# Convolution of the first group on VectorE, another order of units in the last stage, and an end on three engines

**Profile.** The page is one execution under the profiler, slowest core; times in us unless marked ns, Lnnn a source line. Parts: engine busy times, 40 slices in busy tenths (PEclk is TensorE's granted clock), DMA queues, the critical chain, the costliest instruction groups (busy, mean ns, idle before and its releaser), DMA issues.

```text
span 375.3 us, 6088 instructions; the slowest of 8 cores (372.6 to 375.3 us)
## 1 busy us (share of the span) xinstructions
PE 350.3 (93%) x2067; PEld 275.5 (73%) x2067; DVE 259.9 (69%) x621; ACT 224.9 (60%) x462; POOL 183.5 (49%) x219
## 2 busy tenths in 40 slices
PE   6899899999999999999999889988999998999983
PEld 2535376777777777878788769877677776999982
DVE  5675789999968736556777776555877874745555
ACT  3888978677879666697643550215488675444310
POOL 2003455668768677767782323412347574635300
PEclk9999999999999999999999999999999998999997
DMA  6792283000000000000000598000300000000001
GB/s 157 175 256 60 57 249 98 0 0 3 1 1 2 0 0 2 1 1 2 0 0 2 126 301 243 4 2 1 113 2 3 0 2 0 3 2 0 2 2 56
DMA packets 18942, 18.07 MB, mean 48 GB/s; under 512 B 2720, under 2 KB 15360, under 8 KB 18784
## 3 DMA queue, kind: packets, MB, share of 16 engines
q1 hardware_dynamic: 18768, 17.62, 17.2%
q10 hardware_dynamic: 144, 0.07, 0.1%
HBM read 17.15 MB, written 0.52 MB: 47 GB/s over the span
## 4 chain that ended last, share of the span: by engine, by line
PE 61%; DVE 16%; ACT 4%; issue 4%; POOL 2%; POOLq 0%; DVEq 0%; ACTq 0%
PE bank L132 7%; PE bank L134 7%; PE bank L133 7%; PE bank L1924 4%; PE bank L2028 4%; PE bank L2044 4%; PE bank L1737 3%; PE bank L1044 2%; PE bank L1046 2%; PE bank L1045 2%; DVE m_hs L1356 2%; PE bank L1845 2%; PE bank L1748 2%; PE bank L1847 1%; PE bank L1846 1%
## 5 line engine op out<-in xcount | busy, mean ns | idle before, releaser
L1221 POOL TENSOR_TENSOR m_hT_low<-m_hs,m_hT_high 128x512 fp32r<-128x512 f32 x63 | 85.4, 1360 | 42.0 <-ACT m_hT_high L1148 41.9
L1356 DVE TENSOR_TENSOR m_hs<-m_hs,bank 128x512 f32<-128x512 f32 x64 | 43.5, 682 | 34.9 <-ACT m_hs L1142 23.2
L1148 ACT CAST m_hT_high<-m_hs 128x512 fp32r<-128x512 f32 x64 | 39.6, 618 | 16.1 <-DVE m_hs L1356 16.1
L1142 ACT ACTIVATE m_hs<-bank 128x512 f32<-128x512 f32 x64 | 38.3, 599 | 11.0 <-PE bank L134 10.8
L2193 ACT ACTIVATE second_work<-bank,kept_bg 128x256 f32<-128x256 f32 x32 | 13.4, 471 | 27.3 <-PE bank L134 27.3
L2463 DVE SCALAR_TENSOR_TENSOR second_work<-bank,kept_bu,second_work 128x256 f32<-128x256 f32 x32 | 14.0, 479 | 18.7 <-ACT second_work L2193 18.5
L1044 PE MATMUL bank<-m_hT_high,down_high 128*128 128x512 f32 x60 | 23.9, 399 | 0.2 <-DVE stage L1364 0.2
L1045 PE MATMUL bank<-m_hT_low,down_high 128*128 128x512 f32 x60 | 23.6, 393 | 0.0
L1046 PE MATMUL bank<-m_hT_high,down_low 128*128 128x512 f32 x60 | 23.5, 392 | 0.0
L2028 PE MATMUL bank<-wd,second_work 128*128 128x128 f32 x128 | 17.0, 276 | 1.1 <-DVE second_work L2477 1.1
L1924 PE MATMUL bank<-first_work,XN 128*128 128x512 f32 x32 | 17.4, 654 | 0.4 <-DVE l_rz L2297 0.4
(11 more groups left out here) (560 smaller groups left out, 1091.9 us busy)
## 6 DMA issues: line engine op xcount, KB each, us to landing
stage<-in_w_gate_dram SPq DMA_DIRECT2D x8, 256.0 KB, 5.2
stage<-in_w_up_dram SPq DMA_DIRECT2D x8, 256.0 KB, 5.6
stage<-in_w_down_dram SPq DMA_DIRECT2D x8, 256.0 KB, 7.4
wg<-in_Wg_dram SPq DMA_DIRECT2D x1, 2048.0 KB, 13.0
wu<-in_Wu_dram SPq DMA_DIRECT2D x1, 2048.0 KB, 18.7
second_work<-in_bd_dram SPq DMA_DIRECT2D x1, 1024.0 KB, 5.5
const<-in_const_dram SPq DMA_DIRECT2D x1, 704.0 KB, 7.3
se<-in_slots_dram SPq DMA_DIRECT2D x1, 512.0 KB, 8.4
```

Of the source, the lines that this page charges most:

```text
L1142: nc.scalar.activation(hs[m % DEPTH][:, :], gate_bank[m % 2][:, :], ACT.Silu).then_inc(s["silu"], 1)
L1148: nc.scalar.copy(hT[m % DEPTH][0][:, :], hu[m % DEPTH]).then_inc(s["hh"], 1)
L1221: nc.gpsimd.tensor_tensor(hT[m % DEPTH][1][:, :], hu[m % DEPTH], hT[m % DEPTH][0][:, :].bitcast(F32), ALU.subtract).then_inc(s["h"], 1)
L1356: v.tensor_tensor(hu[m % DEPTH], hs[m % DEPTH][:, :], up_bank[m % 2][:, :], ALU.mult).then_inc(s["hu"], 1)
```

**Timings so far.**

| | before |
|---|---|
| time, median of 3 runs | 376.74 us (376.57 to 377.02) |
| the profiled execution's own time | 377.12 us |
| its span, slowest core | 375.3 us (cores 372.6 to 375.3) |
| TensorE busy | 350.3 us, 93% |
| VectorE, ScalarE, GpSimd busy | 259.9, 224.9, 183.5 us |
| chain that ended last | TensorE 61%, VectorE 16%, ScalarE 4% |
| first block, TensorE from 18.4 to 42 us | busy without a pause, granted clock 1.00 |
| last stage, 308 to 314 us | TensorE busy 4.64 of 6 us, clock 0.90 |
| last stage, 314 to 320 us | TensorE busy 6.00 of 6 us, clock 0.81 |
| one of three copies of the selector on ScalarE | 1.25 us |

**Computes.**

```python
# first mixer, on layernorm(x); HID = 192, K = 4
gate, u = split(einsum('ntc,hc->nth', x, Wi))
u = conv1d_depthwise_causal(u, conv_w, K=4) + conv_b
forget, inp = split(einsum('nth,gh->ntg', u, Wg) + bg)
alpha = exp(-8 * softplus(forget_base) * sigmoid(forget))
xt = sqrt(1 - alpha**2 + 1e-6) * sigmoid(inp) * u
h = scan(h = alpha * h + xt)
x = x + einsum('nth,ch->ntc', gelu(gate) * h, Wo)
# first mixture: 8 experts, dense, silu(g) * u, weighted sum   (two side jobs are moved here)
# second mixer: a delta rule                                   (not touched)
# last mixture: 16 experts x 64 slots
logits = einsum('bnd,esd->bnes', layernorm(x), slot_embeds_normed)
dispatch = softmax(logits, axis=tokens); combine = softmax(logits, axis=all slots)
slots = einsum('bnd,bnes->besd', x, dispatch)
eout = (gelu(slots @ Wg + bg) * (slots @ Wu + bu)) @ Wd + bd
out = x + einsum('bns,bso->bno', combine, eout)
```

**Change tried.** First block: for the first group TensorE makes one product per half of the channels, without taps; ScalarE scales it by the last tap and adds the bias, and VectorE adds the other three taps, each as a multiply-add of the shifted product. The convolution for the second group stays on TensorE. The projection for the first group's gate moves ahead of its decays, that of the second group's behind the product with Wo, and so do the second group's Gelus. Small columns come in one DMA, tap rows after the other weights. ScalarE's third selector copy moves behind the second group's Gelus, and there is one table load less. 15 products without use stand behind the first group's projection.

Last stage: the two units of slot half 1 of the last two sequences come last, so that experts 0 to 7 can start when six units are done; the two halves of expert 0's products are put into the last unit. The last expert's down product has a bank of its own. At the end ScalarE divides and GpSimd adds for the first two sequences, VectorE does both for the others. In the first mixture a copy of weights comes behind the hidden product of its turn, and the slots' variance one turn after its statistics.

```diff
-        WARM = 18
+        WARM, FILL = 13, 15
 # GpSimd, first block
                 pool.wait_ge(F.s["y"], 2)
-                staging.low(pool, p, 2)
-                staging.low(pool, p, 3, [0])
+                staging.low(pool, p, 2, [0, 1])
                 pool.wait_ge(s["minus"], 1)
                 next_norm.inverse_root(pool, nc, 0, left["exponent"][:, :])
+                staging.low(pool, p, 2, [2])
+                staging.low(pool, p, 3, [0])
 # ScalarE, first block
+                def scale_bias(c):
+                    act.wait_ge(s["u_ps"], c + 1)
+                    a.activation(F.half(F.u, c), F.bank[1 + c][0:HC, :], ACT.Identity, bias=cb[:, c:c + 1],
+                                 scale=cw[:, (c + 1) * TAPS - 1:(c + 1) * TAPS]).then_inc(s["scaled"], 1)
...
-                load_set(4, ACT.Exp)
-                add_bias(F, 0)
+                load_set(4, ACT.Tanh)
                 select(0)
-                add_bias(F, 1)
+                act.wait_ge(s["sp"], 9)
+                act.wait_ge(s["hbg"], 1)
+                for c in range(3):
+                    F.decay(act, nc, c, c)
                 copy_turned(G)
-                select(2)
-                act.wait_ge(s["spF"], 7)
-                act.wait_ge(s["hbg"], 1)
-                for c in range(4):
-                    F.decay(act, nc, c, c)
+                F.decay(act, nc, 3, 3)
                 load_set(5, ACT.Sqrt)
                 act.wait_ge(s["quarter"], 1)
                 F.square_root(act, nc)
                 gelu(F)
-                gelu(G)
                 add_bias(G, 0)
                 staging.high(act, a.copy, 2)
                 add_bias(G, 1)
+                gelu(G)
+                select(2)
                 load_set(6, ACT.Exp)
 # TensorE, first block
-                for q in range(2):
-                    convolve_sequence(q)
-                convolve(F, 1)
-                turn(G)
+                    project_sequence(q)
+                pe.wait_ge(gate_in, 16)
+                project(F)
+                for _ in range(FILL):
+                    mm(banks[4][:, :], warm[:, 0:P], warm[:, :], start=True, stop=True)
                 pe.wait_ge(loaded, 16 * len(loads))
                 pe.wait_ge(s["u"], 2)
-                for c in range(4):
+                for c in range(3):
                     forget_input(nc, F, c)
-                pe.wait_ge(F.s["tanh"], 2)
-                project(F)
+                turn(G)
+                pe.wait_ge(F.s["tanh"], 1)
+                forget_input(nc, F, 3)
                 convolve(G, 0)
-                project(G)
                 convolve(G, 1)
                 pe.wait_ge(F.s["tanh"], 4)
                 recurrence_out(pe, nc, F, wo, F.bank[2]).then_inc(s["out_ps"], 1)
+                project(G)
                 pe.wait_ge(s["u"], 4)
-                pe.wait_ge(s["gelu"], 4)
+                pe.wait_ge(s["gelu"], 2)
 # VectorE, first block
+                def tap(c, k):
+                    n, behind = 2 * (TAPS - 2 - k) + c, TAPS - 1 - k
...
+                    added = v.scalar_tensor_tensor(u[:, :, behind:], taken[:, :, 0:SEQ - behind], cw[:, c * TAPS + k:c * TAPS + k + 1], u[:, :, behind:], ALU.mult, ALU.add)
...
+                norm.variance(dve, nc, X, 2)
+                tap(0, 2)
+                tap(1, 2)
+                tap(0, 1)
+                tap(1, 1)
...
+                tap(0, 0)
+                tap(1, 0)
...
+                norm.invert(dve, nc, 2)
+                norm.apply(dve, nc, X, XN, 2).then_inc(s["xn"], 1)
                 staging.high(dve, v.tensor_copy, 0)
                 staging.low(dve, v, 0)
...
                 staging.high(dve, v.tensor_copy, 1, [2])
-                staging.low(dve, v, 1, [0])
                 F.gate_input(dve, nc, 1)
-                staging.low(dve, v, 1, [1, 2])
...
+                staging.low(dve, v, 1, [0, 1])
 # first mixture
-        SLOTS_MEAN, SLOTS_ROOT, SLOTS_NORM = (17, 19), (17, 19), (19, 26)
+        SLOTS_MEAN, SLOTS_ROOT, SLOTS_NORM = (17, 19), (18, 20), (20, 26)
 # last stage
-        UNITS = 2 * NSEQ
+        ORDER = ((0, 0), (0, 1), (1, 0), (1, 1), (2, 0), (3, 0), (2, 1), (3, 1))
+        UNITS = len(ORDER)
...
+                def hidden_half(e, n):
+                    bank, done = ((gate_bank[e % 2], "gate_ps"), (up_bank[e % 2], "up_ps"))[n]
+                    pe.wait_ge(s["slT"], UNITS - 2 if e < E1 // 2 else UNITS)
+                    pe.wait_ge(s["w_low"], 2 * e + n + 1)
+                    weights = high_at(e, n), of_expert(w_low[n], e)
+                    for f in range(FC1):
+                        last = product(nc, bank[:, f * EC:(f + 1) * EC], cut(weights, f * P, P), cut(slT, e * EC, EC))
+                    last.then_inc(s[done], 1)
...
+                shift_tokens(UNITS - 1)
+                pe.wait_ge(wloaded, 48)
+                pe.wait_ge(s["CT"], 2 * (UNITS - 1))
+                hidden_half(0, 0)
+                turn_parts(UNITS - 1)
+                hidden_half(0, 1)
+                spread_sums(UNITS - 1)
+                shift_slots(UNITS - 1)
+                slots(UNITS - 1)
...
                     pe.wait_ge(s["h"], e + 1)
-                    if e:
+                    if 0 < e < E1 - 1:
                         pe.wait_ge(s["eo"], 2 * e)
...
+        def down_at(e):
+            return down_bank[e % 2] if e < E1 - 1 else gate_bank[(e - 1) % 2][:, 0:EC]
 # the end: GpSimd, ScalarE, VectorE
+                for i in range(NSEQ):
+                    pool.wait_ge(s["divided"], i + 1)
+                    p.tensor_tensor(part(X, i), part(X, i), weighted[:, i * EW:i * EW + P], ALU.add).then_inc(s["yadd_first"], 1)
...
+                for i in range(NSEQ):
+                    act.wait_ge(s["rt"], i // 2 + 1)
+                    values = weighted[:, i * EW:i * EW + P]
+                    a.activation(values, values, ACT.Identity, scale=rt[:, i:i + 1]).then_inc(s["divided"], 1)
...
                 for b in range(NSEQ):
                     for i in range(2 * b, 2 * b + 2):
                         add_tokens(i)
-                    if b:
-                        add_sequence(b - 1)
-                add_sequence(NSEQ - 1)
+                    invert_sums(b)
+                for b in range(NSEQ // 2, NSEQ):
+                    add_sequence(b)
```

More of the change, by code:

```diff
@@ L739, in turn, with project_sequence @@
                     last.then_inc(s["xT_ps"], 1)
-                def convolve_sequence(q):
+                def project_sequence(q):
                     pe.wait_ge(s["xT"], q + 1)
[L743 to L748, removed]
+                    pe.wait_ge(wi_in, 16)
+                    for c in range(2):
+                        last = mm(F.bank[1 + c][0:HC, q * SEQ:(q + 1) * SEQ], wi[:, HID + c * HC:HID + (c + 1) * HC], F.xT[:, q, TAPS - 1:], start=True, stop=True)
+                        if q:
+                            last.then_inc(s["u_ps"], 1)
                 def convolve(B, c):
@@ L798, in norm_x @@
                     norm.apply(dve, nc, X, XN, i).then_inc(s["xn"], 1)
+                def tap(c, k):
+                    n, behind = 2 * (TAPS - 2 - k) + c, TAPS - 1 - k
+                    if k == TAPS - 2:
+                        dve.wait_ge(s["scaled"], c + 1)
+                    else:
+                        dve.wait_ge(s["tap"], n - 1)
+                    u = F.half(F.u, c).rearrange("p (q t) -> p q t", q=2)
+                    taken = F.bank[1 + c][0:HC, :].rearrange("p (q t) -> p q t", q=2)
+                    added = v.scalar_tensor_tensor(u[:, :, behind:], taken[:, :, 0:SEQ - behind], cw[:, c * TAPS + k:c * TAPS + k + 1], u[:, :, behind:], ALU.mult, ALU.add)
+                    if k:
+                        added.then_inc(s["tap"], 1)
+                    else:
+                        added.then_inc(s["u"], 1)
@@ new lines, in _ @@
+                tap(1, 2)
+                tap(0, 1)
+                tap(1, 1)
+                dve.wait_ge(s["softplus"], 1)
+                v.tensor_scalar(sp[:, 4:6], sp[:, 2:4], 1.0, None, ALU.add).then_inc(s["absolute"], 1)
+                tap(0, 0)
+                tap(1, 0)
+                dve.wait_ge(s["absolute"], 2)
+                v.tensor_scalar(sp[:, 8:10], sp[:, 4:6], 1.0, None, ALU.subtract).then_inc(s["sp"], 1)
+                dve.wait_ge(s["sp"], 1)
+                v.tensor_scalar(rate[:, :], sp[:, 8:10], 0.0, None, ALU.is_equal).then_inc(s["sp"], 1)
@@ new lines, in _ @@
+                dve.wait_ge(s["softplus"], 2)
+                dve.wait_ge(s["sp"], 2)
+                v.tensor_tensor(sp[:, 8:10], sp[:, 8:10], rate[:, :], ALU.add).then_inc(s["sp"], 1)
+                v.tensor_tensor(sp[:, 6:8], sp[:, 6:8], rate[:, :], ALU.add).then_inc(s["sp"], 1)
+                dve.wait_ge(s["sp"], 4)
+                v.reciprocal(sp[:, 8:10], sp[:, 8:10]).then_inc(s["sp"], 1)
+                v.tensor_tensor(sp[:, 6:8], sp[:, 6:8], sp[:, 2:4], ALU.mult).then_inc(s["sp"], 1)
@@ new lines, in _ @@
```

(47 more changed lines are left out.)

106 lines of the change are left out of this document (44 added, 62 removed).

**Effect.** New time over old: 1.0379, so slower.

| | before | changed |
|---|---|---|
| time, median of 4 runs | 376.77 us (376.57 to 377.02) | 391.15 us (390.99 to 398.44) |
| ratio, with its 95% interval | | 1.0379 (1.0356 to 1.0401) |
| the profiled execution's own time | 377.12 us | 391.08 us |
| its span, slowest core (all cores) | 375.3 us (372.6 to 375.3) | 389.0 us (374.2 to 389.0) |
| TensorE busy | 350.3 us, 93% | 366.2 us, 94% |

The changed kernel is slower by 3.8%. TensorE has 15.9 us more of busy time, GpSimd 1.1, ScalarE 0.1, VectorE 0.3 less. The first look goes to the cores, one by one: span and mean granted clock of TensorE in the changed kernel.

What follows compares the result with a forecast made beforehand. TensorE was taken to bound the kernel. The terms +2.3 (first block), -1.5 (last unit) and -1.65 (end, last down product included) summed to -0.85, so 375.9 us, between 373.6 and 378.4; faster 0.50, same 0.17, slower 0.33.

Steps and rivals of the forecast that it cites:

- A first block longer by 2.3 us: End of the first block: second group's projection, Gelus and a selector copy behind the product with Wo, ending near 45.6 us: +2.3 us.
- The clock falls to 1.2 GHz behind 4 us of idle time: Start of the mixture: TensorE's idle time drops its clock, so the mixture starts at half speed: +2 us, towards 378.9 us.
- The second half of that case: Last unit of the last stage: TensorE's clock falls there all the same: +1 us, towards 378.9 us.
- -1.5 us in the last unit: Last unit of the last stage: halves of the first expert's projections fill waits, so the first down product comes sooner: -1.5 us.
- -0.85 us at the last down product: Last down product: another bank removes its wait of 1.11 us for VectorE: -0.85 us.
- -0.8 us at the end: End of the kernel: half of VectorE's closing multiply-adds go to ScalarE and GpSimd: -0.8 us.
- At most 0.2 us: Mixture: its two moved side jobs give a gain of at most 0.2 us.

**Why the prediction was wrong.**

The prediction was 375.9 us (373.6 to 378.4) from a sum of -0.85 us; measured were 391.15 us, +14.4.

**The main cause of the +3.8% is the granted clock, not the change's work; the step that failed is that the sum had no term for such a loss.** In the profiled execution four of eight cores ran at 0.81 of the full clock from about 55 to 214 us and took 388.1 to 389.0 us. The four that stayed at 1.00 in that stretch took 374.2 to 374.6, and the slowest core of the kernel before 375.3. Products follow each other at 0.26 us at 0.81 instead of 0.23. The prediction's worst case was a brief fall of the clock, 378.9 us.

Two further measurements of the same program on other chips show that the loss comes with the chip as much as with the kernel. There the changed kernel took 376.7 us (3 of 4 executions) and 376.5 us (9 of 10), while the kernel before beside it took 390.5 us or more in 6 of 7 and 17 of 25. Without the 0.81 on either side the ratio is 0.9997 (0.9981 to 1.0012): the change is worth nothing that can be measured. In the first measurement it was the other way round, 4 of 4 for the changed kernel against 0 of 4 for the one before.

What brings the 0.81 is settled in part. In the first block of before it began near 15 us, some 5 us into TensorE's convolution; with ten products of no use put into the start, the kernel before had it in 0 of 10 executions, against 17 of 25 without them. On the three later chips kernels with the old first block, unfilled, had it in 44 of 54 executions and kernels with the new one in 5 of 37, so the first block has a part in it, and there in favour of the change. The idle stretch that the change makes ahead of the mixture is neither enough for it nor needed: three more selector copies in the kernel before made one of 4.97 us, and six of eight cores came back to 1.00 behind it; with the changed kernel's own stretch filled it still came in 2 of 11 executions. Why it began at 55 us, behind that stretch, in the profiled execution of the first measurement remains open; it didn't happen again in 14 executions, of which two had a longer and deeper loss (415 us) that was not profiled.

**"A first block longer by 2.3 us" was mis-sized; it was 1.1.** The order of events was right: the product with Wo ran at 32.1 us (32.8 was said), the second group's projection took 1.88 us behind it, the table load that had begun at 36.49 began at 37.72, and ScalarE's shift ended at 44.38 instead of 43.31. The missing 1.2 us: the operand was ready at 31.9 and not at 32.8, and the Gelus behind the projection ended at 36.43 and not at 37.5, so 1.1 us earlier; the tail from the table load to the shift's end took 6.66 us, not 6.8.

**"The clock falls to 1.2 GHz behind 4 us of idle time" stood in the prediction only as the strongest way to a slower kernel; it was what happened, on all 24 cores of the three profiled executions of the changed kernel.** With TensorE idle for 3.97 us, the clock was 0.50 (1.2 GHz) for 3.4 to 6.8 us near the mixture's start. On the core compared here (number 2, free of the 0.81, against the slowest core of before) the lag behind the kernel before had grown from 1.08 to 2.97 us at the last unit, so +1.9 where +2 had been named; on the cores with the shortest fall it grew by 0.5 only. What failed here is the choice of the likeliest case. The second half of that case, a fall in the last unit all the same, did not happen: the slots product took 1.96 us instead of 3.36.

**"-1.5 us in the last unit" was -1.98, and mostly for another reason than filled waits.** The lag fell from 2.97 to 0.99 us between the token shift and the first down product. On cores of before whose clock stayed at 1.00 there, the same way took 7.69 us, against 7.39 in the changed kernel: filled waits are worth 0.30. The other 1.68 us are the fall to 0.50 that half of the cores of before had in this unit, and that none of 64 profiled cores with the new order had. That the filling is what keeps the clock is likely by these counts, but no run changed it alone.

**"-0.85 us at the last down product" was -0.85** (the lag fell from 0.99 to 0.14 us): it waited 0.24 us for VectorE instead of 1.11.

**"-0.8 us at the end" was -1.05** (0.14 to -0.91): VectorE's last addition ends at 372.16 us instead of 373.07.

**"At most 0.2 us" from the mixture's two moved side jobs left out a cost.** TensorE now waits 0.54 us for VectorE near 103 us, and on 24 of 56 profiled cores the clock fell to 0.50 behind that wait, for 0.8 to 1.3 us of time. The core compared here had the wait without the fall.

The sum of what was measured on that core against the slowest of before, 1.08 + 1.89 - 1.98 - 0.85 - 1.05 = -0.91 us, lies beside the -0.85 that was forecast, but by misses that cancel: 1.2 too much for the block, 1.9 too little for the clock, 0.7 too little for the last stage. That the executions without the 0.81 (376.5 us) lie inside the forecast range is luck in this sense.

Where the gain went: with the old order at the first block's end and all else of the change kept, the kernel took 373.43 us, 3.3 less than the changed one on the same chip without the 0.81, and 3.2 less than the one such execution of before there (376.63). On the slowest core the last stage is faster by 3.9 us. A projection, two Gelus and a selector copy, put behind the product with Wo, give nearly all of it back, as a later start of the mixture (1.1) and as the half clock behind the idle time (1.9).

**What to carry to other kernels.**

Read span and granted clock of every core before a ratio is believed. Where half of the cores show the old time at the old clock, the difference is not in the work; it then takes the kernel before beside it, on more than one chip, and counts of executions instead of medians, to say whose it is. Compare a core with one whose clock did the same: most of what looked like filled waits here (1.68 of 1.98 us) was a clock that no longer fell. A job that moves behind the last dependence of a block can be paid twice, once as idle time of the engine that bounds the kernel and once as the clock behind it; about 1 us of lateness became 3 here. Try products without use where TensorE stands still ahead of a long dense stretch, and try the start of the kernel first: in the kernel before ten of them cost nothing that could be measured (1.0003), and a 14 us loss seen in two thirds of the executions without them was in none of the ten with them.

**What the hardware showed.**

- A clock of 0.81 that lasts some 160 us. It ran from 54.7 to 214.2 us on a core of the changed kernel and from 14.9 to 174.6 on a core of the one with the old first block. TensorE was busy before, in and behind it (25 of 25 us from 165 to 190, around the end at 174.6), and it ended by itself. In the profiled executions it came to cores in pairs (0 and 1, 2 and 3, 4 and 5), to one pair or to two.
- The Trainium skill, "TensorE: Matmul & The Clock Gate", Part 1, describes a limiter that takes a whole die to 13/16 of the clock once three of its cores run dense matmuls, and holds it while the load lasts. The level agrees with the trace (13/16 = 0.8125, and 0.81 here). In the profiled executions the rest differs: two of the four cores of each die had it (0 and 1, 4 and 5) while the other two ran the same dense products at 1.00; it ended with the load unchanged; and 9 of 10 executions of the changed kernel on the third chip had all eight cores at full clock but for short stretches. Nearer to it come the executions of 414.71 and 415.31 us, not profiled, where all four cores of one die had a mean of 0.81 to 0.83. How often the 0.81 comes is therefore something to count for a kernel and a chip: 17 of 25 executions of the kernel before and 1 of 10 of the changed one on the same chip.
- Short idle stretches do not tell by themselves what the clock will do. Behind 3.97 to 3.99 us all of 24 profiled cores fell to 0.50; behind 2.63 to 2.66 us 6 of 8 did (cores 0 and 1 stayed at 1.00 in the same execution); behind 2.45 to 2.48 us 6 of 8; behind 0.73 to 0.75 us none of 16, and behind 1.16 us none of 8 in the kernel before.
- The clock also fell to 0.50 near 105 us, for about 3 us, on 24 of 56 profiled cores, some 2 us behind a wait of only 0.54 us. The three profiled executions with the side jobs of before, which have no such wait, show no such fall (0 of 22 cores that were not at 0.81). No run here took the wait out by itself.
